# GAT, gated and max message passing over 212,500 edges: gate and filter operands left in PSUM and spread over four edge passes, copying and clearing inside the edge stage, the last stage storing into the output

## What was changed

- L0 now works on one gate and filter unit per two groups, and each of the four passes up to the third attention pass takes 52 of them. The biases are split into three bf16 parts in a new small stage and put into PSUM by a matmul against ones; the sigmoid on ScalarE and the product on VectorE read PSUM directly, so the two bias additions go.
- In the attention passes VectorE reads the edge weights from PSUM when it scales the rows.
- In the last message pass the edge weight times its column is added to the turned rows as VectorE reads them from PSUM, 512 wide; the 16 additions of 128 and ScalarE's copy go. The edge weights come as a row that a DMA spreads over all partitions (`edge_row`, stored by the layout stage).
- In both sorts the one-hot matrices are made tile by tile, 128 and 98 wide, in place of two wide comparisons per group.
- Copying x and clearing `placed` move from stages of their own into the edge stage, on ScalarE's queue.
- The last stage stores into the output; the closing copy goes.

```diff
-def stage_edges(nc, sb, psum, sem, k, src, dst, weight, sort_meta, key_rows):
+def stage_edges(nc, sb, psum, sem, k, src, dst, weight, sort_meta, key_rows, x, x_padded, cleared):
...
+        @block.gpsimd
+        def _(pool):
+            nc.gpsimd.memset(zeros[:, :], 0.0).then_inc(zeroed, 1)
+
+        @block.scalar
+        def _(act):
+            act.dma_start(x_padded[0:N, :], x).then_inc(copied, 16)
+            act.wait_ge(zeroed, 1 + UP)
+            act.dma_start(x_padded[N:NP, :], zeros[0:NP - N, 0:D]).then_inc(copied, 16)
+            for v in cleared:
+                h = v.shape[1]
+                act.dma_start(v.rearrange("(p c) h -> p (c h)", p=P), zeros[:, 0:(EP + P) // P * h]).then_inc(copied, 16)
+            act.wait_ge(copied, 16 * (2 + len(cleared)) + UP)
+
...
-    hot = [sb(f"hot{h}", [P, P + NB, TPR], BF16) for h in range(2)]
-    short = [sb(f"short{h}", [P, 2 * TPR], BF16) for h in range(2)]
+    hot = [sb(f"hot{h}", [P, TPR, 2, P], BF16) for h in range(2)]
...
-                    nc.vector.tensor_copy(short[h][:, :], meta[h][:, :]).then_inc(s["shortened"], 1)
-                    dve.wait_ge(s["shortened"], q + 1 + UP)
-                    for part, n_hot in ((0, P), (1, NB)):
-                        nc.vector.tensor_tensor(hot[h][:, part * P:part * P + n_hot, :], wide_iota[:, 0:n_hot, :],
-                                                over_blocks(short[h][:, part * TPR:(part + 1) * TPR], n_hot), ALU.is_equal)
 
                     def compare(c):
                         i, n = c % 2, q * CH + c
 
                         dve.wait_ge(s["answered"], (q * (2 * CH) + 2 * (c - 1) if c else q * (2 * CH)) + UP)
...
+                        for t in range(QUAD * c, QUAD * c + QUAD):
+                            for half, n_hot in ((0, P), (1, NB)):
+                                nc.vector.tensor_scalar(hot[h][:, t, half, 0:n_hot], iota[:, 0:n_hot],
+                                                        meta[h][:, half * TPR + t:half * TPR + t + 1], None, ALU.is_equal)
...
-                                last = nc.tensor.matmul(ps_count[:, :], hot[h][:, 0:P, t],
-                                                        hot[h][:, P:P + NB, t], start=False,
+                                last = nc.tensor.matmul(ps_count[:, :], hot[h][:, t, 0, :],
+                                                        hot[h][:, t, 1, 0:NB], start=False,
                                                         stop=True, skip_group_check=True)
...
+            if edge_row is not None:
+                sp.dma_start(edge_row, cols[1][:, :]).then_inc(s["stored"], 16)
+            sp.wait_ge(s["stored"], (64 if edge_row is None else 80) + UP)
...
-    extra = GatedFilters(nc, sb, psum, sem, k, *filters) if filters else None
+    extra = GatedFilters(nc, sb, psum, sem, k, 1, *filters) if filters else None
...
+                        extra.sp(sp, it, 0)
 
...
-                        extra.store(act, it, h)
-                extra.finish(act)
+                    for i in range(2):
+                        extra.copy(act, it, i)
+                        for half in range(2):
+                            extra.gates(act, it, i, half)
+                    extra.store(act, it, 0)
+                extra.finish(act, ROWS // 2)
 
...
-                    if extra and pair in (1, 3, 4, 6):
-                        extra.bias(dve, it, h, (pair - 1) // 3, int(pair in (3, 6)))
-                if extra:
-                    extra.combine(dve, it, h)
+                    if extra and pair in (2, 5):
+                        extra.combine(dve, it, 0, it, h, pair // 5)
...
-                        if extra and pair in (1, 3, 4, 6):
-                            extra.multiply(pe, it, h, (pair - 1) // 3, int(pair in (3, 6)))
-                        if extra and pair == 2:
-                            extra.turn(pe, it, h, 1)
+                        if extra and pair in (1, 4):
+                            extra.multiply(pe, it, h, pair // 4)
...
                         load(turn + 1, 0)
-                    sig.wait(sp, "out_made", turn * 2 + i)
-                    sig.raise_(sp.dma_start(x_out[turn * 2 + i], xs[i][:, :, :]), f"x_stored{i}", 16)
+                    it = turn * 2 + i
+                    sig.wait(sp, "out_made", it)
+                    if more or i == 0:
...
                         sig.raise_(last, product)
+def split_biases(nc, sb, psum, sem, k, b_gate, b_filt, parts):
+
+
+
+    whole, rest, back = (sb(n, [1, 2 * D], F32) for n in ("whole", "rest", "back"))
+    part = sb("part", [1, 3, 2, 2 * D], BF16)
+    loaded, steps, stored = sem("split_loaded"), sem("split_steps"), sem("split_stored")
+    with k.block() as block:
+        @block.sync
+        def _(sp):
+            for i, b in enumerate((b_gate, b_filt)):
+                sp.dma_start(whole[:, i * D:(i + 1) * D], b.rearrange("(o f) -> o f", o=1)).then_inc(loaded, 16)
+            sp.wait_ge(steps, 9 + UP)
+            sp.dma_start(parts, part[:, :, :, :]).then_inc(stored, 16)
+            sp.wait_ge(stored, 16 + UP)
+
+        @block.vector
+        def _(dve):
+            c = Chain(dve, steps)
+            dve.wait_ge(loaded, 32 + UP)
+            c.step(nc.vector.tensor_copy(rest[:, :], whole[:, :]))
+            for i in range(3):
+                c.step(nc.vector.tensor_copy(part[:, i, 0, :], rest[:, :]))
+                nc.vector.tensor_copy(back[:, :], part[:, i, 0, :])
+                c.step(nc.vector.tensor_copy(part[:, i, 1, :], part[:, i, 0, :]))
+                if i < 2:
+                    c.step(nc.vector.tensor_tensor(rest[:, :], rest[:, :], back[:, :], ALU.subtract))
...
-            [sb(f"{x}{i}", [P, 2, 2, D], F32) for i in range(2)] for x in ("before_gate", "gate", "filt"))
+        self.gate = [sb(f"gate{i}", [P, 2, D], F32) for i in range(2)]
...
-        self.b = sb("b_gated", [P, 2, D], F32)
+        self.b = sb("b_gated", [3, 4 * D], BF16)
+        self.ones = sb("ones_gated", [3, P], BF16)
         self.ps_t = psum("ps_attr", [P, 4 * D], F32)
-        self.ps_gf = psum("ps_gate_filt", [P, 4, D], F32)
...
+        self.ps_gf = psum("ps_gate_filt", [P, 2, 2, D], F32)
...
+    def multiply(self, pe, n, i, half):
+        pe.wait_ge(self.made, n * 4 + (2 * i + half) + UP)
+        self.nc.tensor.matmul(self.ps_gf[:, :, :, :], self.ones[:, :], self.b[:, :], start=True, stop=False, skip_group_check=True)
         if half == 0:
             pe.wait_ge(self.copied, n * 2 + i + 1 + UP)
-        pe.wait_ge(self.filtered, (n * 2 + i) * 2 + half + UP)
         for j in range(2):
             t = 2 * half + j
-            last = self.nc.tensor.matmul(self.ps_gf[:, 2 * j:2 * j + 2, :], self.attr_t[i][:, t * P:(t + 1) * P],
-                                         self.w[:, :, :], start=True, stop=True, skip_group_check=True)
+            last = self.nc.tensor.matmul(self.ps_gf[:, j, :, :], self.attr_t[i][:, t * P:(t + 1) * P],
+                                         self.w[:, :, :], start=False, stop=True, skip_group_check=True)
         last.then_inc(self.product, 1)
...
-    def gates(self, act, it, h, i):
-        n = it * 2 + h
-        act.wait_ge(self.biased, (n * 2 + i) * 2 + 2 + UP)
-        act.wait_ge(self.made, n * 2 + i - 1 + UP)
-        self.nc.scalar.activation(self.gate[i][:, :, :, :], self.before_gate[i][:, :, :, :], ACT.Sigmoid).then_inc(self.sigmoid, 1)
-
-    def bias(self, dve, it, h, i, half):
-        nc, n = self.nc, it * 2 + h
-        by_tile = self.ps_gf[:, :, :].rearrange("p (j w) f -> p j w f", w=2)
-        if half == 0:
-            dve.wait_ge(self.sigmoid, n * 2 + i - 1 + UP)
-        dve.wait_ge(self.product, (n * 2 + i) * 2 + half + 1 + UP)
-        nc.vector.tensor_tensor(self.before_gate[i][:, half, :, :], by_tile[:, :, 0, :], over_blocks(self.b[:, 0, :], 2),
-                                ALU.add).then_inc(self.biased, 1)
-        nc.vector.tensor_tensor(self.filt[i][:, half, :, :], by_tile[:, :, 1, :], over_blocks(self.b[:, 1, :], 2),
-                                ALU.add).then_inc(self.filtered, 1)
-
-    def combine(self, dve, it, h):
-        nc, n = self.nc, it * 2 + h
-        dve.wait_ge(self.stored[h], it * 16 + UP)
-        dve.wait_ge(self.filtered, (n * 2 + 2) * 2 + UP)
-        for i in range(2):
-            dve.wait_ge(self.sigmoid, n * 2 + i + 1 + UP)
-            nc.vector.tensor_tensor(self.out[h][:, 4 * i:4 * i + 4, :].rearrange("p (a j) f -> p a j f", a=2),
-                                    self.filt[i][:, :, :, :], self.gate[i][:, :, :, :], ALU.mult).then_inc(self.made, 1)
...
+    def gates(self, act, n, i, half):
+        act.wait_ge(self.product, n * 4 + (2 * i + half + 1) + UP)
+        act.wait_ge(self.made, n * 4 + (2 * i + half - 1) + UP)
+        self.nc.scalar.activation(self.gate[half][:, :, :], self.ps_gf[:, :, 0, :], ACT.Sigmoid).then_inc(self.sigmoid, 1)
+
+    def combine(self, dve, n, h, m, i, half):
+        if i == 0 and half == 0:
```

(139 more changed lines are left out.)

153 lines of the change are left out of this document (57 added, 96 removed).

## The computation

```python
def reference(x, src, dst, edge_attr_128, edge_weight, ...):
    # L0
    support = x @ weight
    out = segment_sum(support[edge_col] * edge_val[:, None], edge_row) + bias
...
    # L1, three times
    e = leaky_relu(alpha_src[src] + alpha_dst[dst], 0.2)
    e = exp(e - segment_max(e, dst)[dst])
    alpha = e / (segment_sum(e, dst)[dst] + EPS)
    out = segment_sum(alpha[:, :, None] * h[src], dst) + b
...
    # L2
    gate = sigmoid(edge_features @ W_gate + b_gate)
    filt = edge_features @ W_filt + b_filt
    messages = gate * filt * (node_features @ W_node + b_node)[edge_indices[:, 1]]
    sums = segment_sum(messages, edge_indices[:, 0])     # then the mean, batch norm, relu
...
    # L3
    msgs = z[edge_dst] @ Wd + z[edge_src] @ Ws + edge_weight[:, None] * ww[None, :] + bm
    agg = segment_max(msgs, edge_dst)
    return relu(z @ W1a + agg @ W1b + b1) @ W2 + b2
...
    # each layer, with h = relu(layernorm(x)):
    x = x + layer(h)
```

## The kernel as it stood

| what | value |
|---|---|
| time, median of 3 | 22164.11 us |
| profiled execution: time, span of the core | 22195.93 us, 22194.2 us |
| busy: PE, DVE, ACT, POOL | 10818.2, 11506.0, 2466.6, 14505.8 us |
| indirect DMAs on POOL: attention passes (L1599) | x4992, mean 1051 ns |
| the same: sum passes (L703), last message pass (L1910) | x3328, 984 ns; x1664, 1045 ns |
| the same: sort by source, by destination (L445) | x1664, 1004 ns; x1664, 995 ns |
| one-hot pair of a sort group on DVE (L341) | 1233 ns and 967 ns |
| two operations of 128x98 on DVE that follow one another (last stages) | starts at 21899.92 and 21900.05 us |
| bias additions on DVE (L1400, L1402) | x832 each, 415 and 413 ns |
| granted TensorE clock: sorts, L0, attention, L2 | 1.00, 0.79, 0.75, 0.66 |

### Profiler output for the unedited kernel

How to read it: one execution, slowest core, us unless ns; L and a number is a source line. 1 busy time by engine, 2 the same in 40 slices (tenths; PEclk the granted TensorE clock), 3 DMA queues, 4 the chain that set the end, 5 groups by cost and what they waited for, 6 DMA issues and landing times. The chain is left out here.

```text
span 22194.2 us, 223298 instructions
## 1 busy us (share of the span) xinstructions
PE 10818.2 (49%) x46701; PEld 8249.6 (37%) x46701; DVE 11506.0 (52%) x38536; ACT 2466.6 (11%) x5484; POOL 14505.8 (65%) x14342
## 2 busy tenths in 40 slices
PE   6666676664466652554424454233333333334344
PEld 4444464443455542343313333122233333222223
DVE  5777677775454543555545555344444444434443
ACT  0000000000211111111101111000011000012221
POOL 0777717775466656777667776677754777457775
PEclk9999999999777775777757777566665666655655
DMA  1333320001233332222222222211122333333333
GB/s 41 101 103 105 101 20 4 4 4 29 80 91 90 91 91 75 70 72 72 69 63 69 72 72 69 47 42 41 41 55 90 102 101 101 105 98 96 97 97 113
DMA packets 1967397, 1600.58 MB, mean 72 GB/s; under 512 B 784983, under 2 KB 1715827, under 8 KB 1950843
## 3 DMA queue, kind: packets, MB, share of 16 engines
q0 software_dynamic: 454464, 740.12, 13.3%
q1 hardware_dynamic: 1054960, 635.67, 10.3%
q10 hardware_dynamic: 457608, 221.53, 3.5%
HBM read 1122.25 MB, written 486.96 MB: 73 GB/s over the span
## 5 line engine op out<-in xcount | busy, mean ns | idle before, releaser
L1599 POOL DMA_INDIRECT p_rows<-gat_table,p_meta x4992 | 5247.5, 1051 | 1665.4 <-issue 1521.2
L703 POOL DMA_INDIRECT p_rows<-table_l,p_meta x3328 | 3274.0, 984 | 1792.8 <-issue 1030.9
L1823 PE MATMUL p_ps_sum<-p_hot,p_rows 128*102 128x256 f32 (+3 forms) x9984 | 2409.2, 393 | 256.3 <-DVE p_hot L1694 255.6
L1715 DVE TENSOR_TENSOR acc<-p_ps_sum,acc 102x256 f32 (+1 forms) x2496 | 1042.8, 418 | 2846.7 <-PE p_ps_sum L1823 2719.5
L660 PE MATMUL p_ps_sum<-p_hot,p_rows 128*128 128x256 f32 (+1 forms) x6656 | 1653.4, 409 | 1615.6 <-DVE p_rows L730 1411.0
L445 POOL DMA_INDIRECT ordered_dst<-p_moved,p_place x1664 | 1655.7, 995 | 946.4 <-issue 525.7
L660 PEld LDWEIGHTS p_ps_sum<-p_hot,p_rows 128*128 128x128 f32 x6656 | 1448.8, 250 | 1877.3 <-issue 1430.4
L1823 PEld LDWEIGHTS p_ps_sum<-p_hot,p_rows 128*102 128x102 f32 (+1 forms) x9984 | 1817.4, 205 | 771.8 <-DVE acc L1715 257.2
L1910 POOL DMA_INDIRECT p_rows<-table_l,p_meta x1664 | 1738.4, 1045 | 541.7 <-issue 531.8
L445 POOL DMA_INDIRECT ordered_src<-p_moved,p_place x1664 | 1670.6, 1004 | 551.8 <-issue 511.8
L420 PE MATMUL p_ps_read<-p_table,p_low_t 128*128 128x98 f32 x6656 | 1731.2, 416 | 0.0
(11 more groups left out here) (310 smaller groups left out, 17876.3 us busy)
## 6 DMA issues: line engine op xcount, KB each, us to landing
p_attr<-ordered_src SPq DMA_DIRECT2D x208, 512.0 KB, 4.2
gated_kept<-p_gated ACTq DMA_DIRECT2D x208, 512.0 KB, 2.8
p_factor<-gated_kept SPq DMA_DIRECT2D x104, 1024.0 KB
best_rows<-p_back ACTq DMA_DIRECT2D x104, 1024.0 KB
p_moved<-in_edge_attr SPq DMA_DIRECT2D x207, 512.0 KB, 5.1
p_rows<-table_l,p_meta POOLq DMA_INDIRECT x4992
p_rows<-gat_table,p_meta POOLq DMA_INDIRECT x4992
sums<-p_out SPq DMA_DIRECT2D x130, 256.0 KB, 2.4
```

The costliest lines, as they stand in the source:

```text
L703: pool.indirect_dma_start(out=rows[h][:, t, :], out_offset=None, in_=table, in_offset=bass.IndirectOffsetOnAxis(ap=index[:, t:t + 1], axis ...
L1599: pool.indirect_dma_start(out=rows[j][:, t, :], out_offset=None, in_=table, in_offset=bass.IndirectOffsetOnAxis(ap=of[:, a, u:u + 1], axis ...
L1715: nc.vector.tensor_tensor(to, ps_sum[pair % SLOTS][0:W, :], to, ALU.add).then_inc(s["added"], 1)
L1823: last = nc.tensor.matmul(ps_sum[pair % SLOTS][0:W, 0:P + q * P], rows[j][:, a * TPR + 2 * pair + q, :], hot[a][:, pair, q * P:P + q * WIN ...
```

## Forecast, written ahead of the run

The prediction took the Pool queue issuing indirect transfers to bound the kernel for most of its time. Terms of -250, +25, -35, -22 and +15 us summed to -267 us: likeliest 21900 us, range 21790 to 22050.

## On the chip

Change in run time: -3.7%.

The changed kernel took 21329.29 us (median of 4 runs, 21317.06 to 21399.97) against 22162.53 us before: a ratio of 0.963 (95% interval 0.9608 to 0.9651), 833 us less. The forecast was 21900 us, range 21790 to 22050. The profiled execution of after is the slowest of the four (21399.97 us).

A forecast was written before the change was run, and what follows sets the result against it.

The forecast's parts named there:

- The other passes and the sorts stay with the Pool queue: Other edge passes, last message pass and sorts: still bound by the Pool queue's indirect transfers; passes change by about 0.
- L0 gains 250 us: First edge pass: with half the units it issues at the fifth pass's rate, 1664 gathers in 2190 us, not 2440: -250 us.
- The third attention pass pays 25 us: Third attention pass: receives the moved units, has VectorE and TensorE to spare; +25 us taken for a possible slower issue rate.
- The small comparisons cost the sorts 2.0 us more per group: Sorts: 32 small comparisons need 4.2 us per group, 2.0 more; still Pool-bound. Opposite case: +520 us; chance of slower 0.08.
- Copying and clearing hide in the edge stage: Ahead of the edge stage: copying and clearing take 46 us and should mostly hide inside that stage, -35 us.
- the stage that splits the biases costs 15: New small stage splitting the biases: +15 us, estimated from the gaps between stages.
- The final copy is worth 22 us: End of the kernel: the final copy, begun at 22171.4 of a span of 22194.2, goes: -22 us.

## Review

### Why the prediction was wrong

**Main cause of the outcome.** The kernel lost 796 us of span between the two traces. 438 of them lie in the sorts (127), the attention passes (165) and the last message pass (146), where the idle time ahead of the Pool queue's issues did not shrink (1665.4 and 1665.6 us in attention, 541.7 and 560.2 in the message pass, 1498 and 1501 in the sorts). They came from the issues themselves: before, VectorE often ran an instruction with both inputs in SBUF when an issue began, and that issue stood until it ended. The old message pass with nothing but one operand of its 16 additions per group moved to PSUM took 2104 us in place of 2270. With the wide comparisons put back the sorts took 118 us more, and with the scaling of attention's rows reading SBUF again the three passes took 96 us more. The rest of attention's gain was not reversed by a run; before the change 100 issues there, 59 us over, stood under the gate product, which now reads PSUM. The other large part, 319 us, is L0, where halving the gate and filter units took TensorE's stalls away (299.6 to 2.1 us; another 33 us came from shorter issues, 971 to 951 ns): with whole units put back L0 grew by 306 us.

1. *The other passes and the sorts stay with the Pool queue, so they change by about 0.* This is the step that failed. That they were bound by the Pool queue was right; that the queue's own pace was fixed was not. The rows showed 984 ns for one issue in the sum passes and 1045 and 1051 in others, and the forecast took each as given and did not ask what differed. The shortest issues took 942 to 957 ns in every pass. The long ones stood under VectorE's two-input instructions, in the sorts and the message pass nearly all of them; in attention those were 302 of 523 us over, and most of the rest fell under one-hot comparisons. Measured: one issue in the message pass 1045 to 946 ns; the sorts -127 us, attention -165, message pass -146.
2. *L0 gains 250 us, as it rises to L2's rate.* The mechanism, that whole units in every group made the queue wait for TensorE, was right; the size was too small, 319 us measured. The pass taken as the yardstick was slowed itself. L2 multiplies rows and factors, both in SBUF, and 83 of its issues per pass are held by that (78 us over); L0 had a product with two SBUF inputs too, the gate product (37 us over), whose filter operand now stays in PSUM, and it reached 395 issues per 500 us, not 380.
3. *The third attention pass pays 25 us for the units moved to it.* It took 2202 us after 2238, 36 less. No run takes the units out of this pass alone, so their own price is not known; with them it takes as long as the two passes before it (2212 and 2190 us).
4. *The small comparisons cost the sorts 2.0 us more per group, which fits into the wait for scattering.* The net came out, partly by luck: that wait went from 3.8 us per group (310.1 us in 81) to 1.9 (154.5 in 83), and the sorts did not become bound by VectorE. The comparisons themselves took 5.1 us per group (1.28 us for every eight of the 32) and not the 4.2 forecast, 3.1 more than the 2.03 before; but the 16 instructions of a group that pick from these matrices now follow one another at 0.18 us and not 0.25, 1.1 us less. The gain in them came from what was taken away: with the two wide comparisons put back they took 118 us more.
5. *Copying and clearing hide in the edge stage, and the stage that splits the biases costs 15.* Forecast -35 and +15, -20 together; measured about -24 and +8, -15 together, so two errors largely cancelled. The loads of the edge stage took 119 us in place of 99 with the copies beside them, so the hiding was partial; the new stage took 8 us. *The final copy is worth 22 us*: measured 21.

The strongest rival for the freed passes was that they had become faster because the work on VectorE and ScalarE got shorter. For the message pass it falls by the run that kept the old work, 16 additions of 343 ns per group and ScalarE's copy, and moved one operand: 2104 us. A second rival, that any work on VectorE slows an issue, falls by a pair of added instructions: 416 additions of 660 ns in the message pass cost nothing with one input in PSUM (pass 2122.6 us, issue 945 ns), and 36 us with both in SBUF (2158.8, 977 ns).

The Trainium skill, SBUF — State Buffer, "Who interferes with whom", states that a VectorE instruction with two SBUF inputs contends with a GpSimd instruction that reads SBUF. By that rule, the trace agrees: 203 of 264 issues that began under such an addition were long, and 0 with one input in PSUM. The same section of the Trainium skill reports a probe in which a tensor_tensor did not stall a DMA, and infers as the reason that descriptor generation needs the write interface; for these indirect issues the measurement says otherwise.

What stays open: how much of attention's remaining hold can go. 984 issues there still stood long under one-hot comparisons, which read one tensor from SBUF (274 us over), and 344 under additions to the accumulator, which read one operand from PSUM (59 us over); no run changed either, so an operand in PSUM is not shown to free every instruction. A change also shifts the phase between VectorE and the Pool queue, so a price from one pass is only rough in another: the added additions with both inputs in SBUF cost 36 us where 100 to 150 had been expected, and putting attention's scaling back cost 112 where 150 to 180 had been expected. Why the new form of the message pass (additions 512 wide as VectorE reads the turned rows) takes 18 us more than the old one with its operand in PSUM (2122 and 2104 us) was not tried either; in the changed kernel its queue waits 15 us for index tiles and 8 for TensorE.

### What to carry to other kernels

When the Pool queue's indirect DMAs set the pace, compare the mean time of one issue with its minimum before calling the pace fixed; if they differ, look at which VectorE instruction runs as the long issues begin. If it reads two tensors from SBUF, leave one of them in PSUM: even an operand copied to PSUM once, outside the loop, gave the 146 us of 2270 here. Then count again, as the issues may now fall under the next instruction: in attention the scaling's operand in PSUM took away 251 us of hold and gained 96. And do not take a stage's rate as the goal for another one before checking what slows the first.

### What the runs showed of the hardware

- An indirect DMA's issue on the Pool queue is sensitive only at its start. An addition of 665 ns with both inputs in SBUF that began 0.007 to 0.3 us after the issue's start left it at 945 ns; one that began 0.004 to 0.026 us before it held it for about 0.5 us (1472 ns). Held issues ended 0.82 us after the addition did, however much of it had been left (203 issues, 0.81 to 0.83). Of the undisturbed 945 ns that leaves 0.13 us ahead of the point where an issue stands, an estimate from these two figures; the 64 issues that began with at most 0.17 us of an addition left took 948 ns on average.
- The hold can outlast one instruction: a train of 16 additions of 345 ns each held one issue, the one at 19715.63 in the rows above, for 1.6 us (2.58 us in all), until the train ended and the scans, which have a PSUM input, began. Of the 291 issues that began under these trains 103 stood until the train's end; the others lost little or nothing, as the one just before it, which began under the same train and ended after 1.01 us.
- The queue and VectorE can lock in step: all 552 issues that began under the attention scaling were long, and in such stretches they came every 1.66 us in place of 1.25.
- One-hot comparisons with a single SBUF tensor input go with long issues too in some passes. In attention after the change, 984 of 1108 issues that began under the f32 comparisons were long, 0.28 us each, 274 us in the three passes; timeline rows of after:

```profile
9038.84 1.35 POOL L1640 DMA_INDIRECT p_rows<-gat_table,p_meta  x1 [0.30 <-issue]
9040.50 1.35 POOL L1640 DMA_INDIRECT p_rows<-gat_table,p_meta  x1 [0.30 <-issue]
...
9038.84 0.54 DVE L1733 TENSOR_SCALAR p_hot<-iota,p_meta 128x128 f32<-128x128 f32 x2
9039.29 0.95 DVE L1723 TENSOR_TENSOR p_rows<-p_rows,p_ps_x 128x768 f32<-128x768 f32 x1
```

  The issue that began with the pair of comparisons was 0.4 us longer, and again ended 0.82 us after the pair did (9039.38, 9040.19). In L0 of the same trace only 80 of 450 were longer, by 0.1 us, in L2 79 of 293, by 0.1 us, and under the bf16 comparisons of the sorts 24 of 818. What makes the difference was not tried.
